# Layer 1's weights through a bf16 table in device memory, in an eight-core two-layer kernel

### What does this kernel compute?

```python
# layer 0
xn = layernorm(x)
x = x + attention(xn) * silu(experts(xn) + shared(xn))   # the product with W_o is done in layer 1's stage
# layer 1
xn = layernorm(x); xt = layernorm(xn)
xp = shift_by_one_token(xt)
K = (xt*mk + xp*(1-mk)) @ Wk.T
V = (xt*mv + xp*(1-mv)) @ Wv.T
R = sigmoid((xt*mr + xp*(1-mr)) @ Wr.T)
S = scan(state * decay + K)
s = xn + (R * (S*first + K) * V) @ Wo.T
g = silu(relu(xn @ W1 + b1) @ W2 + b2)      # W1 1024x4096, W2 4096x1024
x = x + s * g
```

### What does the change do?

A table `wl1` of 104 bf16 tiles (128x8x128) is added in device memory: 8 for `wo`, 32 for `w1`, 8 each for `wk`, `wv`, `wr` and `wo1`, 32 for `w2`.

- The 40 tiles of `wo1` and `w2` are converted from f32 to the table by GpSimd-issued DMAs from device memory to device memory, in the second expert pass, one for each step (two at its first).
- The 64 tiles of `wo`, `w1`, `wk`, `wv`, `wr` are converted into their SBUF place by GpSimd at their first use, as before; SyncE then stores each from its place to the table. A place whose tile is stored is free only when the store is done as well.
- The other 376 loads are bf16 from the table, issued by SyncE in the order of the stream.
- The first chunk loads its `wo` tiles once, not twice: the stream has 440 tiles. All 8 are held until both groups of the first projection are done.
- GpSimd's order in layer 1 is new: first all conversions, with the loads of chunk 0 and the first half of chunk 1's outputs among them; the second half of chunk 1's outputs is loaded after the last conversion; then, chunk by chunk, outputs, store of the result, tokens.

```diff
 def pool_experts(g, t, s, aps, dram, top):
@@
-        elif NT - 19 <= j < NT - 19 + N_EARLY:
-            load_weight(g, t, s, aps, j - (NT - 19))
+        elif j >= NST:
+            for kind, k in TABLED[i:i + (2 if j == NST else 1)]:
+                if i >= 2:
+                    g.wait_ge(s[f"wc{i % 2}"], 16 * (i // 2))
+                g.dma_start(out=dram["wl1"][WAT[kind] + k], in_=aps[kind][k]).then_inc(s[f"wc{i % 2}"], 16)
+                i += 1
+            if NT - 19 <= j < NT - 19 + N_EARLY:
+                cast_weight(g, t, s, aps, j - (NT - 19))
@@ def weight_stream():
-    out = [("wo", 0, k) for k in range(16)]
+    out = [("wo", 0, k) for k in range(8)]
@@
+TABLED = [("wo1", k) for k in range(8)] + [("w2", k) for k in range(32)]
@@
+def place_free(e, s, n):
+
+    if n >= NPOOL:
+        weight_used(e, s, n - NPOOL)
+        if n - NPOOL in CAST_NO:
+            row_stored(e, s, CAST_NO[n - NPOOL])
+
+
+def cast_weight(g, t, s, aps, n):
+
     kind, ci, k = STREAM[n]
-    if n >= NPOOL:
-        weight_used(g, s, n - NPOOL)
-    src = aps[kind][k % 8 if kind == "wo" else k]
-    g.dma_start(out=t.pool[n % NPOOL][:], in_=src).then_inc(s[f"pw{n % NPOOL}"], 16)
+    c = CAST_NO[n]
+    place_free(g, s, n)
+    if c >= 8:
+        cast_done(g, s, c - 8)
+    g.dma_start(out=t.pool[n % NPOOL][:], in_=aps[kind][k]).then_inc(s[CAST_SEM[c % 8][0]], 16)
+
+
+def sp_weight(sp, t, s, dram, n):
+
+    if n in CAST_NO:
+        c = CAST_NO[n]
+        cast_done(sp, s, c)
+        if c >= 4:
+            row_stored(sp, s, c - 4)
+        sp.dma_start(out=dram["wl1"][row(n)], in_=t.pool[n % NPOOL][:]).then_inc(s[f"ws{c % 4}"], 16)
+        return
+    place_free(sp, s, n)
+    kind, ci, k = STREAM[n]
+    if (kind, k) in TABLED:
+        i = TABLED.index((kind, k))
+        sp.wait_ge(s[f"wc{i % 2}"], 16 * (i // 2 + 1))
+    else:
+        row_stored(sp, s, CAST_NO[CAST[row(n)]])
+    sp.dma_start(out=t.pool[n % NPOOL][:], in_=dram["wl1"][row(n)]).then_inc(s[f"pw{n % NPOOL}"], 16)
@@ def sp_l1(sp, t, s, aps, dram):
     sp.dma_start(out=t.b2[:], in_=aps["b2"]).then_inc(s["b2"], 16)
+    for n in range(len(STREAM)):
+        sp_weight(sp, t, s, dram, n)
@@ def pool_l1(g, t, s, aps, xtok, out, dram):
     load_outputs(g, t, s, dram, 0, 0)
-    load_weight(g, t, s, aps, N_EARLY)
     load_outputs(g, t, s, dram, 0, 1)
-    for n in range(NPOOL, len(STREAM)):
-        load_weight(g, t, s, aps, n)
-        kind, ci, k = STREAM[n]
-
-        if (kind, ci, k) == ("w1", 0, 12):
+    for n in sorted(CAST_NO):
+        if n >= N_EARLY:
+            cast_weight(g, t, s, aps, n)
+
+        if STREAM[n] == ("w1", 0, 12):
             load_outputs(g, t, s, dram, 1, 0)
-        if (kind, k) == ("wk", 2):
-            if ci >= 1:
-                store_out(g, t, s, out, ci - 1)
-            if ci + 1 < NTC:
-                load_tokens(g, t, s, xtok, dram, ci + 1)
-        if (kind, k) == ("wo", 12) and ci >= 1:
-            load_outputs(g, t, s, dram, ci, 1)
-        if (kind, k) == ("w2", 4) and ci + 2 < NTC:
+        if STREAM[n] == ("wk", 0, 2):
+            load_tokens(g, t, s, xtok, dram, 1)
+    load_outputs(g, t, s, dram, 1, 1)
+    for ci in range(NTC):
+        if ci + 2 < NTC:
             load_outputs(g, t, s, dram, ci + 2, 0)
-    store_out(g, t, s, out, NTC - 1)
+        store_out(g, t, s, out, ci)
+        if ci + 2 < NTC:
+            load_tokens(g, t, s, xtok, dram, ci + 2)
+            load_outputs(g, t, s, dram, ci + 2, 1)
```

More of the change, by code:

```diff
@@ L1317, in pool_experts @@
     n = 0
+    i = 0
     for j in range(1, NT):
@@ L1409, with row @@
 DONE = {"w1": ("p_w1", 32), "wk": ("p_k", 8), "wv": ("p_v1", 8), "wr": ("p_r", 8), "w2": ("p_w2", 32)}
+N_WL = 104
+WAT = {"wo": 0, "w1": 8, "wk": 40, "wv": 48, "wr": 56, "wo1": 64, "w2": 72}
+TABLED = [("wo1", k) for k in range(8)] + [("w2", k) for k in range(32)]
+def row(n):
+    kind, ci, k = STREAM[n]
+    return WAT[kind] + (k % 8 if kind == "wo" else k)
+CAST = {}
+for _n, (_kind, _ci, _k) in enumerate(STREAM):
+    if _kind not in ("wo1", "w2") and row(_n) not in CAST:
+        CAST[row(_n)] = _n
+CAST_NO = {n: c for c, n in enumerate(CAST.values())}
+CAST_SEM = [(f"ch{i}", 192) for i in range(4)] + [(f"sgu{i}", 128) for i in range(4)]
 def weight_used(e, s, n):
@@ L1415, in weight_used @@
     if kind == "wo":
-        e.wait_ge(s["p_uo"], 8 * ci + 4 * (k // 8) + 4)
+        e.wait_ge(s["p_uo"], 8 if ci == 0 else 8 * ci + 4 * (k // 8) + 4)
     elif kind == "wo1":
@@ L1421, in weight_used, with cast_done, row_stored @@
         e.wait_ge(s[sem], per * ci + k + 1)
-def load_weight(g, t, s, aps, n):
-    kind, ci, k = STREAM[n]
-    if n >= NPOOL:
-        weight_used(g, s, n - NPOOL)
-    src = aps[kind][k % 8 if kind == "wo" else k]
-    g.dma_start(out=t.pool[n % NPOOL][:], in_=src).then_inc(s[f"pw{n % NPOOL}"], 16)
+def cast_done(e, s, c):
+    name, base = CAST_SEM[c % 8]
+    e.wait_ge(s[name], base + 16 * (c // 8 + 1))
+def row_stored(e, s, c):
+    e.wait_ge(s[f"ws{c % 4}"], 16 * (c // 4 + 1))
+def place_free(e, s, n):
[4 more added lines that the diff above has]
+def cast_weight(g, t, s, aps, n):
+    kind, ci, k = STREAM[n]
+    c = CAST_NO[n]
[12 more added lines that the diff above has]
+    place_free(sp, s, n)
+    kind, ci, k = STREAM[n]
+    if (kind, k) in TABLED:
[4 more added lines that the diff above has]
+    sp.dma_start(out=t.pool[n % NPOOL][:], in_=dram["wl1"][row(n)]).then_inc(s[f"pw{n % NPOOL}"], 16)
 def weight(te, t, s, kind, ci, k):
     n = PLACE[kind, ci, k]
-    te.wait_ge(s[f"pw{n % NPOOL}"], 16 * (n // NPOOL + 1))
+    if n in CAST_NO:
+        cast_done(te, s, CAST_NO[n])
+    else:
+        before = [m for m in range(n % NPOOL, n + 1, NPOOL) if m not in CAST_NO]
+        te.wait_ge(s[f"pw{n % NPOOL}"], 16 * len(before))
     return t.pool[n % NPOOL]
@@ L1446, in pe_update @@
         te.wait_ge(*((s["l1c"], EARLY_LOADS) if ci == 0 else (s["at"], 16 * ci)))
-    w = [weight(te, t, s, "wo", ci, 8 * pair + ic)[:].rearrange("p a b -> p (a b)") for ic in range(8)]
+    w = [weight(te, t, s, "wo", ci, (8 * pair if ci else 0) + ic)[:].rearrange("p a b -> p (a b)") for ic in range(8)]
     for it in (2 * pair, 2 * pair + 1):
@@ L2008, in build_program @@
         "wdn1": nc.dram_tensor("wdn_bf1", [ROWS, 4096], BF16, kind="Internal").ap(),
+        "wl1": nc.dram_tensor("wl1", [N_WL, 128, 8, 128], BF16, kind="Internal").ap(),
         "aout": nc.dram_tensor("aout", [128, 8, T], BF16, kind="Internal").ap(),
```

### What did one profiled run look like?

How to read it: one execution, slowest core, us unless ns; L and a number is a source line. 1 busy time by engine, 2 the same in 40 slices (tenths; PEclk the granted TensorE clock), 3 DMA queues, 4 the chain that set the end, 5 groups by cost and what they waited for, 6 DMA issues and landing times.

```text
span 3221.6 us, 38455 instructions; the slowest of 8 cores (3182.2 to 3221.6 us)
## 1 busy us (share of the span) xinstructions
PE 2614.9 (81%) x12636; PEld 1223.4 (38%) x12636; DVE 1175.2 (36%) x1573; ACT 810.2 (25%) x1187; POOL 866.2 (27%) x1214
## 2 busy tenths in 40 slices
PE   6896859988888677877998997888387987987997
PEld 6442324433333233333444443334133333333443
DVE  3311102378888512212222222222453353443422
ACT  2211100046776611111111111112223114114221
POOL 0032001223222233333333232322232332332322
PEclk9998979999999888888999999889698998998999
DMA  7989993657877968889445546664598998997996
GB/s 213 189 191 153 124 143 93 92 89 117 123 111 120 167 126 185 177 170 188 145 139 169 193 162 197 209 194 132 140 201 153 167 182 161 175 187 149 175 164 119
DMA packets 193103, 506.14 MB, mean 157 GB/s; under 512 B 54801, under 2 KB 60434, under 8 KB 177170
## 3 DMA queue, kind: packets, MB, share of 16 engines
q0 software_dynamic: 145040, 389.74, 65.3%
q1 hardware_dynamic: 47874, 113.94, 11.1%
HBM read 1054.76 MB, written 172.75 MB: 381 GB/s over the span
## 4 chain that ended last, share of the span: by engine, by line
PE 53%; DMA 27%; DVE 7%; issue 6%; ACT 4%; POOL 3%; another core or an unknown queue 1%; SPq 1%; DVEq 0%; ACTq 0%; POOLq 0%
DMA gu_sb<-wgu_bf,widx 7%; PE ps L1554 6%; PE ps L1170 6%; DMA xs<-x_slots 6%; PE ps L1197 5%; PE ps L1183 5%; PE ps L1505 4%; PE ps L1521 4%; DMA shared<-so 3%; DMA pool<-wo 3%; DVE rc L1078 3%; PE ps L661 3%; PE ps L667 3%; ACT expT L1059 3%; DMA xt<-xtok 2%
## 5 line engine op out<-in xcount | busy, mean ns | idle before, releaser
L1170 PE MATMUL ps<-gu_sb,xT 128*128 128x512 bf16 x1248 | 323.6, 406 | 105.0 <-DMA gu_sb<-wgu_bf,widx 104.0
L1270 DVE TENSOR_TENSOR h<-sge,ps 128x512 bf16<-128x512 f32 x156 | 107.3, 688 | 724.8 <-PE ps L1183 719.3
L1059 ACT ACTIVATE expT<-ps,neg 128x1024 bf16<-128x1024 f32 (+1 forms) x320 | 298.7, 985 | 147.5 <-PE ps L1028 144.1
L1197 PE MATMUL ps<-dn_sb,hT 128*128 128x512 bf16 x1248 | 311.4, 395 | 22.3 <-DMA dn_sb<-wdn_bf,widx 21.2
L1210 ACT ACTIVATE sge<-ps 128x512 f32<-128x512 f32 x156 | 93.2, 597 | 934.3 <-PE ps L1170 934.3
L1282 POOL DMA_INDIRECT gu_sb<-wgu_bf,widx x156 | 155.0, 994 | 566.1 <-PE ps L1183 526.4
L1183 PE MATMUL ps<-gu_sb,xT 128*128 128x512 bf16 x1248 | 300.4, 384 | 0.0
L1429 POOL DMA_DIRECT2D pool<-w x256 | 136.7, 552 | 427.5 <-PE ps L1461 132.0
L1554 PE MATMUL ps<-pool,h 128*128 128x512 bf16 x1024 | 228.5, 387 | 17.7 <-ACT carry_x L1631 9.1
L1505 PE MATMUL ps<-xnb,pool 128*128 128x512 bf16 x1024 | 227.2, 382 | 11.5 <-ACT h L1638 11.5
L1170 PEld LDWEIGHTS ps<-gu_sb,xT 128*128 128x128 bf16 x1248 | 126.0, 103 | 279.2 <-issue 153.6
(11 more groups left out here) (236 smaller groups left out, 3327.1 us busy)
## 6 DMA issues: line engine op xcount, KB each, us to landing
pool<-w POOLq DMA_DIRECT2D x256, 256.0 KB, 10.1
wgu_bf<-wgu POOLq DMA_DIRECT2D x48, 1024.0 KB, 13.5
wdn_bf<-wdn POOLq DMA_DIRECT2D x24, 1024.0 KB, 14.0
pool<-wo POOLq DMA_DIRECT2D x96, 256.0 KB, 11.4
xs<-x_slots SPq DMA_DIRECT2D x78, 256.0 KB, 6.3
y_slots<-y SPq DMA_DIRECT2D x39, 512.0 KB, 5.3
wgu_bf<-wgu POOLq DMA_DIRECT2D x32, 512.0 KB, 9.5
y_part<-y SPq DMA_DIRECT2D x23, 512.0 KB, 5.3
```

The costliest lines, as they stand in the source:

```text
L1059: a.activation(t.expT[g % NE][:, 0:w], t.sc[g % 2][:, 0:w], AF.Exp, bias=t.neg10[:], scale=SCALE).then_inc(s["s_ex"], 1)
L1170: last = te.matmul(t.pb[n % 2], t.xT[j % 2][:, kc, :], t.gu_sb[c][:, 0, kc, :], start=(kc == 0), stop=(kc == 7))
L1197: last = te.matmul(t.pb[6 + hf], t.hT[m % 2][:, mt, :], t.dn_sb[c][:, mt, hf * 512:(hf + 1) * 512], start=(c == 0 and mt == 0), stop=(c == ...
```

### How long did it take before?

| what | value |
|---|---|
| time, median of 3 (range) | 3318.2 us (3252.61 to 3406.91) |
| profiled execution: its time, its span | 3223.36 us, 3221.6 us |
| spans of the 8 cores | 3182.2 to 3221.6 us |
| PE busy | 2614.9 us (81%) |
| VectorE, ScalarE, GpSimd busy | 1175.2, 810.2, 866.2 us |
| core's DMA traffic | 506.14 MB, mean 157 GB/s |
| chain that ended last | PE 53%, DMA 27%, VectorE 7%, issue 6% |
| first and last layer 1 `wo` matmul begin | 2252.4 and 2934.5 us |

### What happened to the run time?

The edit saved 0.64% of the run time.

The changed kernel takes 3231.18 us (median of 4; 3230.45 to 3427.17), its profiled execution 3231.27 us with a span of 3229.4 us. The ratio to the kernel before is 0.9936, with a 95% interval of 0.9907 to 0.9965: about 0.6% faster, well within 2%. Some executions of either kernel have a die at a lower clock and are longer, so the ratio leaves out the longer times, 3318 and 3407 us of the kernel before among them, and compares 3251 and 3253 us with 3230 to 3231 us. Later executions of the kernel before took 3236 to 3254 us, the one with the first trace 3223 us.

The account below looks back on a forecast made before the run. Layer 1 was taken as bound by TensorE, which waits 132 us for weights at group changes. Terms -12 - 72 + 18 + 18 - 19 + 8 gave about 59 us less: 3255 us, between 3150 and 3325 us.

Parts of the forecast that it names:

- Chunks 1 and 2 lose their weight waits, 72 us with the clock: Layer 1, chunks 1 and 2: most wo, wv and w waits gone, about 31 us each, plus 5 us from clock.
- The 40 conversions from device memory to device memory cost 8 us: Second expert pass: the 40 conversions there may cost 8 us by contention.
- Converting and storing costs 18 us in the wk, wv, wr part of chunk 0: Chunk 0: each tile converted and stored, 2.24 us, takes longer than eight matmuls, so this part waits some 18 us longer.
- Against it stand 19 us of wo and w waits saved in chunk 0: Chunk 0: some 19 us of wo and w waits saved, set against its added costs.
- The later gathers of expert outputs cost 18 us: Chunk 1's second half of outputs, requested about 2468 us instead of 2438 us, delays dependent transposes: 18 us lost.
- 12 us less at the start of the layer: Start of layer 1: of a 43.8 us wo wait beside the expert-output gathers, only about 12 us comes back.
- The forecast's rival: Conversions and stores choke expert gathers and chunk 0, 60 us more, later gain eaten: about 3385 us; slower by over 2%: 0.10.

### Why the prediction came out as it did

The forecast was 3255 us, from a sum of terms that gives 59 us less than before (3259 us, strictly); 3231 us was measured. That lies in the forecast range, and the direction and the largest term were right, but the total fitted partly by luck. It was counted from 3318 us, while the executions that the ratio compares took 3251 and 3253 us, and the range, 3150 to 3325 us, held the case of no change at all. The gain was about 20 us, 0.6%, a third of the 59, because four of the terms were too small or wrong. "Faster by over 2%" had been given 0.46 and "within 2%", which came, 0.44.

The main cause of the measured outcome is that making the table takes back nearly all of what it brings. The second and third of layer 1's four chunks of 512 tokens (chunks 1 and 2), where TensorE had waited for weights, became 38 and 39 us shorter; making the table cost 31 us in the second expert pass and, with the gathers that the new order makes late, 42 us in the first chunk (chunk 0).

- *Chunks 1 and 2 lose their weight waits, 72 us with the clock.* Right: 77 us. On one core the waits for weights in them fell from 77 to 5 us; the DMA share fell from 0.91 to 0.63 and the mean granted clock rose from 0.90 to 0.98. With the loads given back to GpSimd, in their old place behind its gathers and stores, about 61 us were still there, so the reads from the table are the cause, and leaving GpSimd is worth only about 8 us a chunk.
- *The 40 conversions from device memory to device memory cost 8 us.* This step failed most: 31 us. Added alone to the kernel before, they lengthened the pass from 546 to 583 us. The forecast put them at 8 us "by contention" without a row of that pass behind it. The DMA engines were only 0.59 busy there, but TensorE waits for each step's tokens and gate weights, and those waits grew (36.4 to 54.3 us and 33.3 to 40.3 us on one core), most where layer 1's first loads fall too; another 10 us on that core are the same matmuls at a mean granted clock of 0.92 in place of 0.95.
- *Converting and storing costs 18 us in the wk, wv, wr part of chunk 0.* Right in kind and near in size: 13 us. With the stores left out the part went back to 44 us from 56, and stores of the same size from a tile that nobody waits for gave 56 us again: it is their traffic, not the SBUF places that they hold.
- *Against it stand 19 us of wo and w waits saved in chunk 0.* Wrong: none were. The two gaps, the waits of TensorE ahead of the `wo` groups of the next chunk, were 24.3 us and became 27.7; with the stores left out they were 1.8 us. The saving was there, and the stores took it. The forecast had the loads free of GpSimd's gathers, but not that they now stand behind SyncE's own stores, which wait for conversions: SyncE issued the first of these `wo` loads 0.9 us before the last `wr` matmul, and the first gap was 14.3 us. With the stores in place and GpSimd issuing the loads it was 16 us before, and the gap 6.1 us. In all, by traffic and by order, the stores cost 39.5 us in chunk 0.
- *The later gathers of expert outputs cost 18 us.* Right in mechanism, too small: the last eight `w1` tiles of chunk 0 went from 14.7 to 40.1 us. With these gathers requested ahead of the second `wo` group they took 14.7 us again, though 15 us of that reappeared in the next gap and in chunk 1; the loads from the table landed later then (median 11.7 us in place of 7.7 in chunk 0 on one core). In full the lateness thus cost about 9 us.
- *12 us less at the start of the layer.* Only 3 us. The wait of 43.8 us for `wo` is gone, but in its place TensorE waits 24.7 us for VectorE, and 18.2 in place of 9.1 us for the first normalised tile: on the chain there still stand the loads of the shared expert's output, 11.6, 4.7 and 5.6 us one after the other, where two of them, 10.6 and 6.7 us, and a `wo` load of 8.6 us stood before (each on the slowest core).

The forecast's rival, conversions and stores that choke the expert gathers and all of chunk 0 and cost 60 us more there, came half true: the second pass and chunk 0 lost 73 us where the sum had 25. The later gain was not eaten, so the kernel did not end slower.

What stays open: how the 39.5 us of the stores divide into traffic and order beyond the two parts named (the second gap above all), whether fewer bytes or the missing conversion makes the loads from the table cheaper, and whether the conversions would cost less at steps where nothing else is loaded.

### What carries over to other kernels?

A table that halves later reads is paid for once with a read, a write and a conversion: price it by stage, and by the waits of the stage that carries it, not by how busy the DMA engines are on average. Idle DMA share is not free room where each step waits for its own transfer: at a share of 0.59, 40 conversions cost 38 us. When an in-order engine's work list is reordered, follow each moved item to the engine that needs it and to what stands behind it there, and look at what the moved items now stand behind themselves.

### What was not expected of the hardware?

- At a DMA share of 0.59, 40 conversions of 512 KB f32 to 256 KB bf16 within device memory made a pass of 546 us 38 us longer, about 0.95 us each; the median landing of a conversion was 6 to 10 us on one core after the change.
- 12.5 MB more on the hardware queue, nearly all stores, hardly changed the engine time of the software queue's 24.12 MB (110 and 113 us of all 16 engines), but added 35 us of its own, and the chunk took 203 us in place of 168 on that core.
- In chunks 1 and 2 a load from the table landed in 4.4 us when SyncE issued it and in 4.5 us when GpSimd did (medians on one core); before, the converting loads there took 12.4 to 15.5 us. The landing did not depend on who issued the load.
